# Three-layer relational graph network on one core: root product ahead of the relation products, count numbers packed and read later, x-row sums from tile 8

## The chip, the cores and the metric

The kernel runs on one core of a Trainium2 chip. The metric is the device time of one execution in microseconds (us), median of three runs. TensorE is called PE, VectorE DVE, ScalarE ACT, GpSimd POOL and SyncE SP.

## The reference

A graph of N = 6250 nodes with D = 256 features and E = 200000 edges, sorted by their target node `dst`, each with a source `src` and one of R = 8 relations. Three layers, then a residual and a layer norm, all in float32:

```python
def _rgcn_layer(x, W, root, bias, src, dst, seg):
    agg = jax.ops.segment_sum(x[src], seg, num_segments=N_REL * N_NODES)
    agg = agg.reshape(N_REL, N_NODES, -1)
    return jnp.einsum('rnd,rde->ne', agg, W) + x @ root + bias
seg = edge_type * N_NODES + dst
h = x
for l in range(N_LAYERS - 1):
    h = jax.nn.relu(_rgcn_layer(h, weights[l], roots[l], biases[l], src, dst, seg))
h = jax.nn.sigmoid(_rgcn_layer(h, weights[-1], roots[-1], biases[-1], src, dst, seg))
x = _layernorm(x + h)
```

`dst` is dense at the low nodes (6250 u^2 with u uniform), so the first nodes have far more edges than the last.

## The kernel before

**Tables.** Nodes lie in T = 49 tiles of 128. For each tile and layer the kernel makes y = h W for all eight relations (2048 columns) and the root product h @ root (256 columns), and stores them to the tables `ytab` and `rtab` in DRAM. A layer's sum for a tile of target nodes (a *window*) then gathers, for each chunk of 128 edges, the rows of `ytab` named by relation and source (POOL, an indirect DMA, L480, into a ring of 32 slots; the row numbers are written by ACT, L567 in the layers, L548 for x), and adds them into the bank `acc` by a matmul with a one-hot of the chunk's target nodes (PE, L1174; the one-hots by DVE, L869). Four chunks are a quad.

**Product tile.** On PE: two transposes (L1084, of x in the x stage, of h in the layers) into a bank of their own, `ps_t`; a copy to `h_t` in SBUF; then `products` (L1097 ff.): 16 matmuls of 512 columns (L1103) into four banks `ps_y`, each waiting until the bank's last content was copied (`y_taken`), and four matmul rows of the trace for the root (L1108), which share the first of these banks (`ps_root = ps_y[0][:, 0:D]`) and so wait until its y was copied. The float32 root product of two instructions shows as four rows of the trace, the 8 y instructions as 16. The copies to staging are ACT's in the x stage (`y_take`: L507 for y, L512 for the root, h_t L498) and DVE's in the layers (`empty_products`: L941 for y, L944 for the root; h_t L948). The stores are issued by ACT (L518, L523, in `next_store` y first).

**Stage x.** The tiles of x go through transposes and products first. The first 256 nodes, the heaviest, are not summed in layer 0 over `ytab`: rows of x itself are gathered and summed in XWINDOWS = 16 *x windows* of 16 nodes, between product tiles. `XPARTS` says how many product tiles lie in each x window, and FIRST_X = T - sum(XPARTS) is the first tile with them: tile 12. Before that, tiles 8 to 11 run in a loop of their own on PE, after the tables of the plan (where each window's chunks begin) were made.

**Count units.** For layers 1 and 2 the sums of the heavy nodes use a dense matrix of counts, which is built in layer 0, in *units*: PE opens a pair of banks (L1245), multiplies pairs of one-hots (L1238, made by DVE at L970 and L972), closes them (L1250), and DVE copies the counts out (`keep`, L985). Layer 0 has 47 *build windows* (kind "build"): 17 with four units and then 30 with two. Three numbers of each unit (first chunk column `lo`, number of pairs `many`, pairs before it `past`) are read from `bplan` into registers (L371), on DVE three a unit, on PE two; the window's own numbers are read from the plan (L341), four on DVE and three on PE. In layers 1 and 2 there are 28 "dense" windows, 19 "plain" windows and 2 "tile" windows a layer.

**One window on PE** (`item`): products of the tile s-2 for the next layer, transposes of h of tile s-1 (`transpose_h`, waits `h_ready` and `ht_copied`), the register reads (`count_units`, then inside `add_steps`), L1210 which opens `acc`, the units with the window's quads cut up between them, and L1218 which closes `acc`. **On DVE** (`one_hots`): the reads of the units (`count_units` is evaluated as an argument) and of the window, `before` (the last window's sum: L924, L926, L934 to h), the first quad's one-hots, `after_first` (`empty_products` and the copy of h_t), then the units' one-hots, the quads' one-hots and the units' `keep`.

## Time and profile before

| | |
|---|---|
| runs | 6322.22, 6320.25, 6314.99 us; median 6320.25 |
| profiled execution | 6320.99 us; span 6319.2 us |
| PE matmul, busy | 5102.1 us (81%) |
| PE weight load, busy | 3008.1 us (48%) |
| DVE, busy | 2244.6 us (36%) |
| ACT, busy | 506.8 us (8%) |
| POOL, busy | 3912.7 us (62%) |
| DMA | 974.12 MB, mean 154 GB/s |
| stage x | 0 to about 703 us |
| layer 0, windows with four units | 717 to 1802 us |
| layer 0, windows with two units | 1802 to 2931 us |
| layers 1 and 2 | to 6319 us |

The busy times are of each engine alone; register reads, semaphores and branches are not counted in them. In the page's chain of what ended last, PE has 45%, POOL 20% and "issue" (an engine waited for nothing that the profile shows) 18%.

### The profile page before, as it was taken

To read this page: it belongs to the slowest core of one execution; us is meant where nothing else is said; L and a number is where in the kernel's file an instruction comes from. 1 tells how busy PE (TensorE), PEld (TensorE's weight loads), DVE (VectorE), ACT (ScalarE), POOL (GpSimd) and SP (SyncE) were. 2 spreads that over 40 slices of the span, in tenths; PEclk is the share of its full clock that TensorE was granted. 3 is DMA by queue.
4 is the path that set the end of the run, shared out by engine and by line. 5 is a ranking of instruction groups with operands and counts; after the bars stand their busy time and mean duration, and the time that the engine had idled before them with its cause. 6 is when DMAs were issued, how large, how long until landed. Compare 5 with 4: busy or idle time off the path is not lost.

```text
span 6319.2 us, 96576 instructions
## 1 busy us (share of the span) xinstructions
PE 5102.1 (81%) x16394; PEld 3008.1 (48%) x16395; DVE 2244.6 (36%) x5168; ACT 506.8 (8%) x1506; POOL 3912.7 (62%) x4072
## 2 busy tenths in 40 slices
PE   7899877776777777777778999998876778889665
PEld 3555544343344444434445555555544444555444
DVE  4111455444444444443223333334432222232333
ACT  2222100000000000000000000000000011111111
POOL 0655676555455554443777766657767777677676
PEclk9999988888888878888889999999998889899877
DMA  4555344343344343333466667655545556567343
GB/s 153 183 173 162 117 126 152 119 138 126 119 133 149 112 141 121 122 129 112 141 183 184 205 193 217 207 180 161 168 146 158 151 176 183 168 207 213 106 121 109
DMA packets 619555, 974.12 MB, mean 154 GB/s; under 512 B 198081, under 2 KB 443469, under 8 KB 619469
## 3 DMA queue, kind: packets, MB, share of 16 engines
q0 software_dynamic: 195072, 532.94, 29.1%
q10 hardware_dynamic: 410036, 428.35, 20.3%
q1 hardware_dynamic: 14361, 11.84, 0.6%
q8 instruction: 35, 0.57, 0.0%
q14 instruction: 51, 0.42, 0.0%
HBM read 728.76 MB, written 244.03 MB: 154 GB/s over the span
## 4 chain that ended last, share of the span: by engine, by line
PE 45%; POOL 20%; issue 18%; DVEq 6%; DMA 4%; DVE 3%; ACTq 2%; ACT 1%; POOLq 0%; SPq 0%
PE bank L1174 20%; POOL gath L480 20%; PE bank L1103 8%; PE bank L1269 7%; PE bank L1238 4%; DVEq L371 3%; DMA gath<-ytab,rowslot 3%; PE bank L1108 2%; DVEq L341 2%; PE bank L1250 1%; PE bank L1245 1%; DMA gath<-in_x,rowslot 1%; ACTq L604 1%; ACTq L341 1%; PE bank L1084 1%
## 5 line engine op out<-in xcount | busy, mean ns | idle before, releaser
L480 POOL DMA_INDIRECT gath<-ytab,rowslot x3744 | 3605.5, 963 | 1994.3 <-issue 1091.1
L1174 PE MATMUL bank<-gath,hot 128*128 x9328 | 2588.0, 428 | 543.5 <-SPq L458 459.6
L1174 PEld LDWEIGHTS bank<-gath,hot 128*128 128x128 f32 x9328 | 1876.9, 211 | 1224.2 <-issue 955.3
L869 DVE SCALAR_TENSOR_TENSOR hot<-node_no,base,dst_t 128x256 f32<-128x256 f32 x2142 | 1024.4, 487 | 2172.6 <-PE bank L1174 2136.7
L1103 PE MATMUL bank<-w_sb,h_t 128*128 128x512 f32 x2352 | 1052.2, 601 | 15.8 <-DMA root_sb<-in_L_gnn_roots 6.9
L1269 PE MATMUL bank<-dense 128*128 128x512 f32 x1568 | 702.8, 603 | 33.3 <-DMA dense<-htab 33.3
L1103 PEld LDWEIGHTS bank<-w_sb,h_t 128*128 128x128 f32 x2352 | 442.1, 192 | 538.2 <-issue 517.4
L567 ACT COPY rowslot<-rows_t x936 | 181.0, 193 | 4721.5 <-PE bank L1174 3940.4
L480 POOL DMA_INDIRECT gath<-in_x,rowslot x320 | 304.4, 951 | 389.6 <-ACT rowslot L548 301.8
L1269 PEld LDWEIGHTS bank<-dense 128*128 128x128 f32 x1568 | 297.1, 193 | 383.5 <-issue 341.8
L1238 PE MATMUL bank<-key_hot,low_hot 128*128 x1136 | 317.0, 394 | 62.8 <-DVE key_hot L972 43.0
L924 DVE TENSOR_TENSOR s_sb<-bank,rin 128x256 f32<-128x256 f32 x147 | 62.4, 425 | 791.8 <-issue 495.2
L941 DVE COPY ystage<-bank 128x512 f32<-128x512 f32 x392 | 256.4, 685 | 214.4 <-PE bank L1103 213.2
L1108 PE MATMUL bank<-root_sb,h_t 128*128 128x256 f32 x588 | 177.5, 430 | 176.9 <-DVE ystage L941 174.9
L1210 PE MATMUL bank<-nought 1*128 1x256 bf16 x141 | 45.8, 325 | 324.1 <-issue 324.1
L972 DVE TENSOR_SCALAR key_hot<-iota,unit_key,key_t 128x784 f16 x568 | 280.0, 493 | 0.6 <-issue 0.5
L869 DVE SCALAR_TENSOR_TENSOR hot<-node_no,base,key_t 128x256 f32<-128x256 f32 x190 | 91.1, 486 | 461.1 <-PE bank L1174 412.8
L1108 PEld LDWEIGHTS bank<-root_sb,h_t 128*128 128x128 f32 x588 | 118.7, 210 | 274.0 <-DVE ystage L941 213.7
L1238 PEld LDWEIGHTS bank<-key_hot,low_hot 128*128 x1136 | 120.0, 109 | 266.3 <-issue 248.1
L1210 PEld LDWEIGHTS bank<-nought 1*128 1x128 bf16 x141 | 13.2, 94 | 373.5 <-issue 373.5
L970 DVE TENSOR_SCALAR low_hot<-iota,low_t 128x128 f16 x568 | 154.7, 272 | 28.2 <-issue 20.6
L985 DVE COPY dense<-bank 128x392 f32 (+1 forms) x256 | 132.6, 559 | 11.9 <-issue 8.9
(209 smaller groups left out, 1181.0 us busy)
## 6 DMA issues: line engine op xcount, KB each, us to landing
ytab<-ystage ACTq DMA_DIRECT2D x294, 512.0 KB
gath<-ytab,rowslot POOLq DMA_INDIRECT x3744
dense<-atab ACTq DMA_DIRECT2D x56, 1024.0 KB
atab<-dense ACTq DMA_DIRECT2D x64, 784.0 KB
dense<-atab ACTq DMA_DIRECT2D x56, 768.0 KB
dense<-htab ACTq DMA_DIRECT2D x56, 512.0 KB
dense<-htab ACTq DMA_DIRECT2D x56, 384.0 KB
rtab<-rstage ACTq DMA_DIRECT2D x147, 128.0 KB
```

The source lines that it names most:

```text
L341: return eng.value_load(plan[0:1, ds(t * PLAN + k, 1)], min_val=least, max_val=most)
L371: return eng.value_load(bplan[0:1, ds(u * BPLAN + k, 1)], min_val=least, max_val=most)
L480: pool.indirect_dma_start(out=gath[:, i, :], out_offset=None, in_=table, in_offset=bass.IndirectOffsetOnAxis(ap=rowslot[:, i:i + 1], axis= ...
L567: nc.scalar.copy(rowslot[:, ds((g & (PAIRS - 2)) * 2, 4)], rows_t[:, column((chunk + (g - first)) * 2, 4)]).then_inc(rows_ready, 1)
L869: V.scalar_tensor_tensor(hot[:, 2 * j:2 * j + 2, :], node_no[:, :].unsqueeze(1).broadcast_to([P, 2, P]), base[:, ds(row, 1)], given[:, col ...
L941: V.tensor_copy(ystage[:, k * COLS:(k + 1) * COLS], ps_y[k][:, :]).then_inc(y_taken, 1)
L972: V.tensor_scalar(flat(key_hot[:, ds(slot, 1), :]), iota_16[:, :], unit_key[:, ds(u, 1)], key_t[:, column(at, 1)], ALU.add, ALU.is_equal). ...
L1103: made = mm(ps_y[g][:, :], lhsT=h_t[:, i, k, :], rhs=w_sb[:, l, k, g * COLS:(g + 1) * COLS], start=(k == 0), stop=(k == KD - 1))
L1108: made = mm(ps_root, lhsT=h_t[:, i, k, :], rhs=root_sb[:, l, k, :], start=(k == 0), stop=(k == KD - 1))
L1174: made = mm(acc[:, 0:D], lhsT=hot[:, i, :], rhs=gath_flat[:, ds(of[i], D)], start=False, stop=False)
L1238: made = mm(ps_count[d][:, 0:COUNT], lhsT=flat(low_hot[:, ds(slot, 1), :]), rhs=flat(key_hot[:, ds(slot, 1), d * COUNT:(d + 1) * COUNT]), ...
L1269: made = mm(ps_agg[k][:, :].rearrange("p (g s) -> p g s", s=SEGS), lhsT=blk_h[part][:, i, k * P:(k + 1) * P], rhs=blk_a[part][:, :, i, :], ...
```

## The change

- The root product is computed first in `products`, into the bank that its own tile's transposes used (`ps_t[i]`), and waits for nothing but `ht_copied`; the y products keep their wait for `y_taken` only. The next transposes into that bank wait for `r_taken` (the root was copied out) instead of `ht_copied`.
- The copies and stores take the root first (ACT in the x stage, between the halves of y for its store; DVE and `next_store` in the layers).
- The plan of the units has two numbers instead of four: `lo` and `many` packed in one word (PACK = 10 bits), and `past`. `past` is read once a window and then summed in registers, so that a window reads 1 + units numbers on either engine.
- DVE reads these after the first quad's one-hots, the product copies and the copy of h_t (`units` is a function called after `after_first`), instead of before everything. PE reads the window's and the units' numbers directly behind the products, ahead of the transposes, instead of behind them.
- `XPARTS` has twelve entries of 2 and one of 1 instead of eight and five, so the x windows begin at tile 8; the PE loop over tiles 8 to 11 goes, and SP loads tiles 8 and 9 of x early (EARLY = 10) and only one more by itself.

```diff
-BPLAN = 4
+BPLAN = 2
+PACK = 10
-XPARTS = (8, 4, 4) + 8 * (2,) + 5 * (1,)
+XPARTS = (8, 4, 4) + 12 * (2,) + (1,)
-    EARLY = 8
+    EARLY = 10
-        ps_root = ps_y[0][:, 0:D]
+        ps_root = [bank[:, 0:D] for bank in ps_t]
...
-        def unit(eng, u, k, least, most):
-            return eng.value_load(bplan[0:1, ds(u * BPLAN + k, 1)], min_val=least, max_val=most)
+        def unit(eng, u):
+
+            word = eng.value_load(bplan[0:1, ds(u * BPLAN, 1)], min_val=1, max_val=CP << PACK)
+            return eng.snap((word >> PACK) << 1), eng.snap(word & ((1 << PACK) - 1))
+
+        def units_before(eng, u):
+            return eng.value_load(bplan[0:1, ds(u * BPLAN + 1, 1)], min_val=0, max_val=UNITS * CP)
...
-            with sp.Fori(EARLY, FIRST_X + 2, 2) as t:
-                for i in range(2):
-                    load_x(t, i)
-            load_x(FIRST_X + 2, 0)
+            load_x(EARLY, 0)
...
             def next_store(l, s, t):
                 n = (l + 1) * T + s
+                r_store(n, t, rtab[(l + 1) % 2])
                 for half in range(2):
                     y_store(n, t, half, ytab[(l + 1) % 2])
-                r_store(n, t, rtab[(l + 1) % 2])
...
-            def one_hots(l, t, before, after_first, builders=()):
+            def one_hots(l, t, before, after_first, units=None):
...
                 before()
                 quad(first, first, chunk, used, t, dst_t)
                 after_first()
+                builders = units() if units else ()
+                parts = max(1, len(builders))
...
             def empty_products(n):
+                dve.wait_ge(r_stored, n * 16)
+                dve.wait_ge(r_ready, n + 1)
+                V.tensor_copy(rstage[:, :], ps_root[0]).then_inc(r_taken, 1)
                 for half in range(2):
...
-                dve.wait_ge(r_stored, n * 16)
-                dve.wait_ge(r_ready, n + 1)
-                V.tensor_copy(rstage[:, :], ps_root).then_inc(r_taken, 1)
...
+                past = units_before(dve, w * BATCH)
                 units = []
                 for k in range(stages * BATCH):
                     u = w * BATCH + k if isinstance(w, int) else dve.snap(w * BATCH + k)
-                    units.append((u, unit(dve, u, 0, 0, C), unit(dve, u, 1, 1, CP), unit(dve, u, 2, 0, UNITS * CP)))
+                    chunk, many = unit(dve, u)
+                    units.append((u, chunk, many, past))
+                    past = dve.snap(past + many)
...
                 pe.wait_ge(x_in[i], 8 * (n - i) + 16)
                 if again:
-                    pe.wait_ge(ht_copied, n - 1)
+                    pe.wait_ge(r_taken, n - 1)
                 transposed(xin[:, i, :], i)
...
                 pe.wait_ge(ht_copied, n + 1)
-                if again:
-                    pe.wait_ge(r_taken, n)
+                for k in range(KD):
+                    made = mm(ps_root[i], lhsT=h_t[:, i, k, :], rhs=root_sb[:, l, k, :],
+                              start=(k == 0), stop=(k == KD - 1))
+                made.then_inc(r_ready, 1)
                 for g in range(YG):
...
-                pe.wait_ge(y_taken, n * YG + 1)
-                for k in range(KD):
-                    made = mm(ps_root, lhsT=h_t[:, i, k, :], rhs=root_sb[:, l, k, :],
-                              start=(k == 0), stop=(k == KD - 1))
-                made.then_inc(r_ready, 1)
...
             def transpose_h(l, s):
                 pe.wait_ge(h_ready, l * T + s + 1)
-                pe.wait_ge(ht_copied, (l + 1) * T + s)
+                pe.wait_ge(r_taken, (l + 1) * T + s)
                 transposed(h_sb, 0)
...
+                if kind != "tile":
+                    steps_here = steps_of(l, t)
+                if kind == "build":
+                    units = count_units(s, g)
```

PE in the looped build window with two units, from the root product to the opening of `acc`, before. `bplan` is the table of the units' numbers, `plan` the windows'; a TENSOR_LOAD reads a number into a register.

```order
L1108 MATMUL bank<-root_sb,h_t 128x256 [waits y_taken]
L1108 MATMUL bank<-root_sb,h_t 128x256
L1084 MATMUL bank<-ident,h_sb 128x128 [waits ht_copied,h_ready]
L1084 MATMUL bank<-ident,h_sb 128x128
L371 TENSOR_LOAD bplan
L371 ISA x2
L371 TENSOR_LOAD bplan
L371 ISA x2
L371 TENSOR_LOAD bplan
L371 ISA x2
L371 TENSOR_LOAD bplan
L371 ISA x2
```

Three reads of `plan` (L341) and L1210 follow. The same window with the change, from the last y product on; the root product (L1105, waits `ht_copied`) stands ahead of the y products (L1112).

```order
L1112 MATMUL bank<-w_sb,h_t 128x512
L342 TENSOR_LOAD plan
L342 ISA x2
L342 TENSOR_LOAD plan
L342 ISA x2
L342 TENSOR_LOAD plan
L342 ISA x2
L377 TENSOR_LOAD bplan
L377 ISA x2
L373 TENSOR_LOAD bplan
L373 ISA x2
L373 TENSOR_LOAD bplan
```

```order
L1091 MATMUL bank<-ident,h_sb 128x128 [waits r_taken,h_ready]
L1091 MATMUL bank<-ident,h_sb 128x128
L1209 MATMUL bank<-nought 128x256
L1247 MATMUL bank<-nought 128x392 [waits count_taken]
```

The four `bplan` reads became three, all six reads stand ahead of the transposes (now waiting for `r_taken`), and nothing stands between the transposes and the opening of `acc`.

DVE in the same window, before, behind six reads of `bplan` (L371) and four of `plan` (L341):

```order
L924 TENSOR_TENSOR s_sb<-bank,rin 128x256 [waits r_in,acc_ready]
L926 TENSOR_TENSOR z_sb<-s_sb,bias_all 128x256 [waits acc_taken]
L934 TENSOR_SCALAR h_sb<-z_sb 128x256 [waits h_stored,z_ready]
...
L941 COPY ystage<-bank 128x512 [waits y_ready,y_stored0]
L941 COPY ystage<-bank 128x512 [waits y_ready]
L941 COPY ystage<-bank 128x512 [waits y_ready,y_stored1]
L941 COPY ystage<-bank 128x512 [waits y_ready]
L944 COPY rstage<-bank 128x256 [waits r_ready,r_stored]
L948 COPY h_t<-bank 128x256 [waits xt_done]
L963 UNCONDITIONAL_BRANCH
```

and with the change, behind the four reads of `plan` alone:

```order
L943 COPY rstage<-bank 128x256 [waits r_ready,r_stored]
L948 COPY ystage<-bank 128x512 [waits y_ready,y_stored0]
L948 COPY ystage<-bank 128x512 [waits y_ready]
L948 COPY ystage<-bank 128x512 [waits y_ready,y_stored1]
L948 COPY ystage<-bank 128x512 [waits y_ready]
L952 COPY h_t<-bank 128x256 [waits xt_done]
L377 TENSOR_LOAD bplan
L377 ISA x2
L373 TENSOR_LOAD bplan
L373 ISA x2
L373 TENSOR_LOAD bplan
L373 ISA x2
```

The root's copy moved ahead of the y copies, and the reads of the units moved from the window's start to behind the copy of h_t, directly ahead of the count one-hots.

## Rows read from the trace of the kernel before

**Rows 1.** Table of stretches, all build windows of layer 0.
Columns: start:end, length, busy us (instructions) of each engine, granted PE clock as a share of full, DMA share, GB/s.

```profile
717.00:2931.00 2214.00, 1675.44 (x5647) 932.79 (x5645) 1009.66 (x2529) 58.93 (x305) 1195.50 (x1242) 0.84 0.39 127
```

**Rows 2.** Waits of PE, 717 to 1802 us, then 1802 to 2931 us.

```profile
PE bank L1108 <- DVE ystage L941: 105.8, 16, 6.9
PE bank L1210 <- issue: 102.7, 17, 6.2
...
PE bank L1210 <- issue: 163.5, 30, 6.9
PE bank L1108 <- DVE ystage L941: 69.1, 30, 3.2
```

**Rows 3.** Timeline of PE, a build window with two units.

```profile
2519.89 7.87 PE L1174 MATMUL bank<-gath,hot 128*128 x24
...
2535.47 0.28 PE L1218 MATMUL bank<-nought 1*128 1x256 bf16 x1
...
2545.24 1.13 PE L1108 MATMUL bank<-root_sb,h_t 128*128 128x256 f32 x4 [2.43 <-DVE ystage L941]
...
2552.69 0.39 PE L1210 MATMUL bank<-nought 1*128 1x256 bf16 x1 [6.10 <-issue]
...
2556.39 0.83 PE L1250 MATMUL bank<-nought 1*128 1x392 bf16 x2
```

**Rows 4.** Timeline of PE, a build window with four units.

```profile
970.03 0.28 PE L1218 MATMUL bank<-nought 1*128 1x256 bf16 x1
...
984.17 2.07 PE L1108 MATMUL bank<-root_sb,h_t 128*128 128x256 f32 x4 [6.79 <-DVE ystage L941]
...
992.88 0.39 PE L1210 MATMUL bank<-nought 1*128 1x256 bf16 x1 [6.22 <-issue]
...
997.89 0.75 PE L1250 MATMUL bank<-nought 1*128 1x392 bf16 x2
...
1011.88 6.08 PE L1174 MATMUL bank<-gath,hot 128*128 x24 [0.26 <-issue]
```

**Rows 5.** Timeline of DVE, the window of rows 3.

```profile
2542.14 0.42 DVE L924 TENSOR_TENSOR s_sb<-bank,rin 128x256 f32<-128x256 f32 x1 [7.01 <-issue]
...
2544.51 2.47 DVE L941 COPY ystage<-bank 128x512 f32<-128x512 f32 x4
```

**Rows 6.** The line of the unit reads, 969 to 1000 us.
Columns: line, queue, operation, count, ns of one (least/median/most), stretch of the starts.

```profile
L371 DVEq TENSOR_LOAD <-bplan x12: 299/302/324, 969.3 to 977.3; - x12
L371 PEldq TENSOR_LOAD <-bplan x8: 296/298/304, 984.6 to 989.9; - x8
```

**Rows 7.** Timeline of PE, then of DVE, a window of layer 1.

```profile
3250.59 0.28 PE L1218 MATMUL bank<-nought 1*128 1x256 bf16 x1
...
3270.65 0.38 PE L1084 MATMUL bank<-ident,h_sb 128*128 128x128 f32 x2
3270.96 0.28 PE L1210 MATMUL bank<-nought 1*128 1x256 bf16 x1
...
3252.66 0.42 DVE L924 TENSOR_TENSOR s_sb<-bank,rin 128x256 f32<-128x256 f32 x1 [3.33 <-issue]
```

**Rows 8.** Waits of PE, 4652 to 6319 us.

```profile
PE bank L1174 <- SPq L458: 280.3, 108, 6.8
```

**Rows 9.** Groups of POOL, 717 to 1167 us, then its waits, 1802 to 2931.

```profile
L480 POOL DMA_INDIRECT gath<-ytab,rowslot x324 | 312.3, 964 | 138.7 <-issue 94.1 <-ACT rowslot L567 44.6
...
POOL gath L480 <- ACT rowslot L567: 384.4, 57, 17.5
```

**Rows 10.** Timeline of PE in the x stage.

```profile
105.83 0.69 PE L1084 MATMUL bank<-ident,xin 128*128 128x128 f32 x2 [8.41 <-DMA xin<-in_x]
106.31 9.35 PE L1103 MATMUL bank<-w_sb,h_t 128*128 128x512 f32 x16
...
117.49 7.13 PE L1103 MATMUL bank<-w_sb,h_t 128*128 128x512 f32 x16 [0.74 <-ACT rstage L512]
...
629.60 3.62 PE L1174 MATMUL bank<-gath,hot 128*128 x8 [2.53 <-SPq L458]
```

More of the change, by code:

```diff
@@ L496, in h_t_copy, with y_take @@
                 if again:
-                    act.wait_ge(r_ready, n - 1)
+                    act.wait_ge(y_ready, (n - 1) * YG)
                 nc.scalar.copy(h_t[:, i, :, :].rearrange("p k m -> p (k m)"),
                                ps_t[i][:, 0:D]).then_inc(ht_copied, 1)
-            def y_take(n, again=True):
+            def y_take(n, i, again=True):
+                if again:
+                    act.wait_ge(r_stored, n * 16)
+                act.wait_ge(r_ready, n + 1)
+                nc.scalar.copy(rstage[:, :], ps_root[i]).then_inc(r_taken, 1)
                 for half in range(2):
@@ L508, in y_take @@
                     y_store(n, n, half, ytab[0])
-                if again:
-                    act.wait_ge(r_stored, n * 16)
-                act.wait_ge(r_ready, n + 1)
-                nc.scalar.copy(rstage[:, :], ps_root).then_inc(r_taken, 1)
-                r_store(n, n, rtab[0])
+                    if half == 0:
+                        r_store(n, n, rtab[0])
             def y_store(n, t, half, table):
@@ L526, in _ @@
             h_t_copy(0, 0, False)
-            y_take(0, False)
+            y_take(0, 0, False)
             h_t_copy(1, 1, False)
-            y_take(1)
+            y_take(1, 1)
             h_t_copy(2, 0)
@@ L532, in _ @@
                 h_t_copy(t + 1, 1)
-                y_take(t)
+                y_take(t, 0)
                 h_t_copy(t + 2, 0)
-                y_take(t + 1)
+                y_take(t + 1, 1)
             act.wait_ge(plan_in, 48)
@@ L555, in _ @@
                                       x[(n + 3) * P:(n + 3) * P + rows, :]).then_inc(x_in[(n + 3) % 2], 16)
-                    y_take(n)
+                    y_take(n, n % 2)
                     n += 1
@@ L851, in _ @@
             dve.wait_ge(sum_ready, 2)
-            V.tensor_scalar(bplan_c[:, 0:1], uv["lo"][:, :], 2.0, None, ALU.mult)
-            V.tensor_copy(bplan_c[:, 1:2], counts[:, 4:5])
-            V.tensor_tensor(bplan_c[:, 2:3], acc[:, 6:7], counts[:, 4:5], ALU.subtract)
+            V.scalar_tensor_tensor(bplan_c[:, 0:1], uv["lo"][:, :], float(1 << PACK), counts[:, 4:5], ALU.mult, ALU.add)
+            V.tensor_tensor(bplan_c[:, 1:2], acc[:, 6:7], counts[:, 4:5], ALU.subtract)
             rows_of(v, vi, 0, plan_c)
@@ L905, in one_hots @@
                 second = dve.snap(first + 2)
-                parts = max(1, len(builders))
                 before()
@@ L1019, in item @@
                 elif kind == "build":
-                    one_hots(l, t, before, after_first, count_units(s, g))
+                    one_hots(l, t, before, after_first, lambda: count_units(s, g))
                 else:
@@ L1096, in products @@
                 pe.wait_ge(ht_copied, n + 1)
-                if again:
-                    pe.wait_ge(r_taken, n)
+                for k in range(KD):
+                    made = mm(ps_root[i], lhsT=h_t[:, i, k, :], rhs=root_sb[:, l, k, :],
+                              start=(k == 0), stop=(k == KD - 1))
+                made.then_inc(r_ready, 1)
                 for g in range(YG):
@@ L1155, in _ @@
             products(7, 1, 0)
-            with pe.Fori(8, FIRST_X, 2) as t:
-                x_tile(t + 1, 1)
-                products(t, 0, 0)
-                x_tile(t + 2, 0)
-                products(t + 1, 1, 0)
             pe.wait_ge(plan_in, 48)
@@ L1203, in _, with steps_of, add_steps @@
             turn(XWINDOWS - 1)
-            def add_steps(l, t, builders=()):
+            def steps_of(l, t):
                 first, end, twice = planned(pe, t, 0), planned(pe, t, 1, 2), planned(pe, t, 3)
-                step = pe.snap(x_steps + steps * l + twice)
-                before = pe.snap(x_total + total * l + 2)
+                return first, end, pe.snap(x_steps + steps * l + twice), pe.snap(x_total + total * l + 2)
+            def add_steps(first, end, step, before, builders=()):
                 mm(acc[:, 0:D], lhsT=nought[0:1, 0:P], rhs=nought[0:1, 0:D], start=True, stop=False)
@@ L1223, in count_units @@
                     w = pe.snap(w)
+                past = units_before(pe, w * BATCH)
                 units = []
@@ L1226, in count_units @@
                     u = w * BATCH + k if isinstance(w, int) else pe.snap(w * BATCH + k)
-                    units.append((u, unit(pe, u, 1, 1, CP), unit(pe, u, 2, 0, UNITS * CP)))
+                    chunk, many = unit(pe, u)
+                    units.append((u, many, past))
+                    past = pe.snap(past + many)
                 def counted(k):
@@ L1314, in item @@
                 elif kind == "build":
-                    add_steps(l, t, count_units(s, g))
+                    add_steps(*steps_here, units)
                 else:
-                    add_steps(l, t)
+                    add_steps(*steps_here)
                 if kind == "dense":
```

## The prediction, made before the change was run

> **What bounds the kernel now.** I read the stages first (the table of stretches), then who TensorE (PE) waits for in each, then one window of either kind on PE and on VectorE (DVE). The forecast is made against the profiled execution, 6320.99 us, of which 6319.2 are its span; it stands 0.7 us over the median of the three runs.
>
> Layer 0 has 47 build windows: 17 with four count units (717 to 1802 us) and 30 with two (1802 to 2931 us). PE is busy for 1675 of these 2214 us, and GpSimd (POOL) for 1196 [rows 1]. Neither is saturated: something is handed back and forth. PE's waits say what: in the first stretch 105.8 us before the root product (L1108), released by DVE's copy of a bank, and 102.7 us before L1210, "issue", which is PE's own sequencer; in the second 69.1 and 163.5 us [rows 2]. Together that is 208.5 and 232.6 us, on the path, as nothing else of PE's runs in them.
>
> Now one window, time counted from T0, its predecessor's closing matmul (L1218). With two units T0 is 2535.47: the y products end near T0+7.3, the root product starts only at T0+9.8, L1210 follows after 6.10 us more at T0+17.2, and the first unit closes (L1250) at T0+20.9 [rows 3]. With four units T0 is 970.03, and the same points are T0+14.1, T0+22.9 and, 5.0 us behind L1210, T0+27.9 [rows 4]. DVE explains the first wait. It ends the last window's copies (L985) about T0, and adds the layer's sum (L924) only at T0+6.7 with two units [rows 5]: in between it reads numbers into registers, 4 of the window and 3 for each unit. A read takes 0.73 us from start to start on DVE (12 in a row start from 969.3 to 977.3) and 0.76 on PE (8 from 984.6 to 989.9) [rows 6]. PE's reads begin only when the root product, stuck on its wait, has gone: the second wait is a consequence of the first.
>
> In layers 1 and 2 there is no such wait before L1108. There PE waits for gathers, 280.3 us in the last stretch [rows 8]. Whatever PE or DVE gains there is not gained.
>
> **The root product first, and its wait.** It now writes the bank from which h_t was copied, so it needs nothing more than h_t. PE runs root, y products and transposes without a stop: 0.2 + 0.9 + 7.0 + 0.4, to T0+8.5. The wait at L1108 goes, and PE's reads no longer stand behind it. They are 3 of the window, 1 unit start and 2 or 4 packed words, 6 or 8 instead of 7 or 11, and issue right behind the y products: at most 8 x 0.76 = 6.1 us, under 8 us of queued matmuls. That reads really hide so is seen in layer 1, where L1210 follows the transposes at once although PE reads its 3 numbers between them [rows 7]. I cost them at nothing; without that cover they would cost up to 6 us a window.
>
> Here a rule speaks against the gain. By the first-wait reading above, a matmul that waits holds up the reads behind it: PE's first read of the window at 970 starts at 984.6, 0.4 us behind the root product's start [rows 4, 6]. The Trainium skill (Perfetto Trace Analysis, "Per-engine timelines", the TensorE case) has the instruction pushed into a wait queue and the sequencer free at once. By that rule the reads would have run during the wait already, and L1210's 266 us would have another cause that the new order leaves. By that rule, the trace disagrees as far as two waiting matmuls in a row go; it is the rival "reads stay" below.
>
> **DVE's numbers later.** Ahead of L924 only 4 reads are left. Six fewer reads take 4.4 us off, so L924 comes at T0+2.3 (in layer 1, with 4 reads, it comes 2.1 us after L1218 [rows 7]). 2.4 us later, as now [rows 5], DVE takes the root, T0+4.8 to T0+5.2, then the four y banks, the last when its product ends, T0+8.3. The copy of h_t, of the form and so the 0.42 us of L924 [rows 5], ends 0.4 us behind the transposes: T0+8.9. Only then does DVE read the units: 1 + 2 = 3 reads, 2.2 us, or 1 + 4 = 5 reads, 3.6 us, and 0.5 by my estimate for the register arithmetic of four units. **What is late next** is the count one-hots. Today up to four pairs wait ready when PE comes; now PE, ready at T0+9.4, waits for the first pair.
>
> With two units the first pair is ready at 8.9 + 2.2 + 0.3 + 1.0 = T0+12.4, and two turns of about 1.2 us end the unit at T0+14.9, against 20.9: 6.0 us. The idle taken away is 2.43 + 6.10 = 8.5, so the new lateness costs 2.5. With four units the first pair is ready at T0+14.0; three turns of about 1.5 us end the unit at T0+18.5, against 27.9: 9.4 us. Taken away are 6.79 + 6.22 us and 1.2 us of the root's and the transposes' slow pace (2.07 us instead of 1.03, at the 1.2 GHz level) = 14.2, so the lateness costs 4.8.
>
> Over the stretches: 208.5 + 16 x 1.2 - 17 x 4.8 = 146, and 232.6 - 30 x 2.5 = 158. From the first I take 5: windows 2 to 7 (717 to 1167 us) hold 324 gathers of 1.25 us, 405 of 450 us, and POOL stands still for only 44.6 us there [rows 9]. Their gains, about 1 + 5 + 4 x 9.4 = 44, use that up wholly, and some residue of each stall stays. Elsewhere POOL idles for rows 384.4 us in 30 windows [rows 9], 12.8 each, over the 6.0 taken. **Layer 0: 299 us.**
>
> The added wait: the transposes of h now wait until the root is taken (r_taken). Behind them on PE stand L1210 and the whole window; on DVE the copy of h_t. DVE takes the root at T0+5.2, PE asks at T0+8.1: 2.9 us of slack, so nothing.
>
> **X-row sums from tile 8.** Tile 8's input no longer queues behind the plan on SP: the 8.4 us wait at 105.83 goes, and with it the slow pace of tile 7's products (9.35 instead of 7.13 us): 10.6. The 0.74 us wait for ACT's copy of the root goes in four tiles: 3.0. PE's idle where the gathers start stays, 4 tiles earlier. Five x windows with one tile each become four with two and one with one; their stalls are like the 2.53 us at 629.6 [rows 10], and of their sum I estimate that 6 go, a half of five such. The plan comes ready earlier too, but its cover, the products, shrinks by the same. Together **20 us**. Bounds, since SP's loads of the weights of layers 1 and 2 still lie beside the first gathers of x: from -10 (gathers delayed once by a tile's 10 us) to +10.
>
> **Barriers.** Before layers 1 and 2 every y must be stored, and the last tile's y now ends 0.9 us later, behind its root: -2 us. Packing itself costs one VectorE instruction less: 0. The rest of layers 1 and 2: 0, bounds -10 to +10.
>
> Sum: 299 + 20 - 2 = 317, so 6320.99 - 317 = **6004 us**. Bounds of the lateness: were it nothing, 75 + 82 us more; were it twice as large, 157 less (5847 to 6161). I take my value because every link of it is a row, and hold a third of that width, +-50, as likely.
>
> **Rivals.** (1) *The clock comes back.* Each window has a stretch at 1.2 GHz: 24 gather matmuls take 7.87 us behind L1210 with two units, 6.08 elsewhere [rows 3, 4]. If PE's remaining pause (T0+9.4 to 12.4) no longer lowers the clock, 30 x 1.8 = 54 us more: 5950. Against it: in the x stage 2.53 us of idle sufficed for slow quads [rows 10]. The Trainium skill (TensorE: Matmul & The Clock Gate, "Why this matters for your kernels") asks for bursts without long pauses; taken alone it would side with 5950.
> (2) *DVE becomes the bound.* The lateness is larger, by 2 us with two units and 3 with four (reads slowed, as PE's are when DVE builds one-hots): 30 x 2 + 17 x 3 = 111 less: 6115. For it: DVE is now on the path from T0 to the end of the first unit.
> (3) *Reads stay.* PE still idles 6.1 us before L1210: with two units the unit ends at T0+18.5, 3.6 us x 30 lost, with four 0.4 x 17: 6119. Against it rows 7.
> (4) *The new wait bites: slower.* If DVE took the root later than T0+8.1, the transposes would wait in each of the 96 inner windows, layer 1 too. It ends slower once the root is taken later than T0+11.4 on average (3.3 x 96 = 317 us); at T0+12 it would be 6004 + 96 x 3.9 = 6378. DVE's root copy also waits for the store of the last root (r_stored). Against it: that store issues a window earlier, and L924 comes 2.1 us after L1218 where DVE reads 4 numbers [rows 7].
>
> **How the numbers follow.** Chances: forecast 0.65, (1) 0.13, (2) 0.12, (3) 0.05, (4) 0.02, and 0.03 for something between. The range 5930 to 6090 holds the forecast's own width and (1); (2) to (4) are left out. A measurement of this kernel tells about 0.2% (13 us) from no change. All cases but (4) lie more than 190 us below today's time: faster 0.97, same 0.01, slower 0.02.
>
> **What would show it.** Right: no wait before the root product; L1210 directly behind the transposes, with PE's reads inside the y products; before the first count matmul of each window a wait for DVE's key_hot of some 3 us with two units and 4.6 with four; 47 windows in about 1915 us instead of 2214; DVE's L924 near T0+2.3; first x gather near 115 instead of 162 us; layer 2 as long as before. Wrong: waits of PE for r_taken at the transposes, an "issue" wait before L1210 of several us, gathers ending windows 8 to 48, or a layer 1 of another length.

## The result, and the profile after

The changed kernel takes 6148.57 us (median of four runs, 6137.89 to 6165.71) against 6320.16: a ratio of 0.9732, 95% interval 0.9707 to 0.9758. It is faster, by 172 us; 316 were forecast, and the time lies outside the range of 5930 to 6090. The profiled execution took 6165.71 us (span 6163.6), the slowest of the four, 17 us over the median.

Where its 156 us came from, against the profiled execution of before (stages cut at the first matmul of a "tile" sum, and at L1217/L1218, which close `acc`):

| | before | after | measured | forecast |
|---|---|---|---|---|
| x stage, to the first such matmul | 703.1 | 686.1 | -17 | -20 |
| 47 build windows | 2211.1 | 2056.9 | -154 | -299 |
| layers 1 and 2 | 3388.2 | 3401.3 | +13 | -2 |

Between the first two rows lie the two "tile" sums, 16.8 us before and 19.3 after, so the rows add up to 158. Of the 154 us, the windows with four units gave 44 (forecast 141) and those with two 110 (forecast 158).

The table of stretches, the build windows of after (columns as in [rows 1]):

```profile
705.40:2762.30 2056.90, 1700.75 (x5628) 955.48 (x5626) 1024.76 (x2528) 58.82 (x304) 1198.26 (x1238) 0.86 0.42 136
```

PE is not less busy than before but more, 1700.8 against 1675.4 us, though its work is the same [rows 1]. Its waits there (us, times, longest):

```profile
PE bank L1240 <- DVE key_hot L979: 315.9, 255, 4.9
PE bank L1172 <- issue: 16.0, 54, 0.3
PE bank L1240 <- issue: 3.9, 22, 0.2
PE bank L1172 <- SPq L461: 2.7, 9, 0.3
```

Both waits of [rows 2], 441.1 us together, are gone. In their place stands one, for the count one-hots: 316 us, where before there were 43:

```profile
PE bank L1238 <- DVE key_hot L972: 43.0, 126, 0.7
```

About 200 of the 316 us stand ahead of the first pair of a window (4.8 us with four units, 4.0 with two; the forecast named 4.6 and some 3), the rest between the turns. The timeline of PE in the window of [rows 3]:

```profile
2404.53 0.28 PE L1217 MATMUL bank<-nought 1*128 1x256 bf16 x1
2404.74 1.13 PE L1105 MATMUL bank<-root_sb,h_t 128*128 128x256 f32 x4
2405.70 7.03 PE L1112 MATMUL bank<-w_sb,h_t 128*128 128x512 f32 x16
2412.57 0.38 PE L1091 MATMUL bank<-ident,h_sb 128*128 128x128 f32 x2
2412.88 0.28 PE L1209 MATMUL bank<-nought 1*128 1x256 bf16 x1
2413.00 0.49 PE L1247 MATMUL bank<-nought 1*128 1x392 bf16 x2
2417.77 1.49 PE L1240 MATMUL bank<-key_hot,low_hot 128*128 x4 [4.28 <-DVE key_hot L979]
2419.52 1.49 PE L1240 MATMUL bank<-key_hot,low_hot 128*128 x4 [0.27 <-DVE key_hot L979]
2420.94 0.83 PE L1252 MATMUL bank<-nought 1*128 1x392 bf16 x2
```

This much is as forecast: transposes at T0+8.0, L1209 directly behind them, no wait for `r_taken`. The first unit closes at T0+16.4, where 14.9 was forecast and 20.9 measured before. What the forecast had not is seen in a window with four units. PE again, from its second unit on:

```profile
1352.64 1.05 PE L1240 MATMUL bank<-key_hot,low_hot 128*128 x4 [0.26 <-DVE key_hot L979]
1354.36 1.04 PE L1240 MATMUL bank<-key_hot,low_hot 128*128 x4 [0.67 <-DVE key_hot L979]
...
1360.85 1.08 PE L1240 MATMUL bank<-key_hot,low_hot 128*128 x4 [0.18 <-issue]
1362.77 1.08 PE L1240 MATMUL bank<-key_hot,low_hot 128*128 x4 [0.85 <-DVE key_hot L979]
...
1369.56 1.02 PE L1240 MATMUL bank<-key_hot,low_hot 128*128 x4 [0.47 <-DVE key_hot L979]
1371.67 0.50 PE L1240 MATMUL bank<-key_hot,low_hot 128*128 x2 [1.09 <-DVE key_hot L979]
```

The wait in front of a unit's second turn grows from unit to unit: 0.67, 0.85, 1.09 us. The timeline of DVE beside it, the first one-hot of each turn (a turn is two pairs):

```profile
1351.74 0.24 DVE L977 TENSOR_SCALAR low_hot<-iota,low_t 128x128 f16 x1
...
1353.38 0.51 DVE L977 TENSOR_SCALAR low_hot<-iota,low_t 128x128 f16 x1 [0.45 <-PE bank L1240]
...
1359.89 0.25 DVE L977 TENSOR_SCALAR low_hot<-iota,low_t 128x128 f16 x1
...
1361.75 0.25 DVE L977 TENSOR_SCALAR low_hot<-iota,low_t 128x128 f16 x1 [0.62 <-PE bank L1240]
...
1368.59 0.25 DVE L977 TENSOR_SCALAR low_hot<-iota,low_t 128x128 f16 x1
...
1370.61 0.25 DVE L977 TENSOR_SCALAR low_hot<-iota,low_t 128x128 f16 x1 [0.80 <-PE bank L1240]
```

A turn takes 1.64, 1.86 and 2.02 us. The trace puts DVE's pause down to PE, but the same pause falls in the same place in every turn, and grows with the unit. Over all windows with four units the median turn of units 1 to 4 was 1.69, 1.28, 1.27, 1.26 us before, and is 1.75, 1.68, 1.85, 2.01; with two units it was 1.19 and 1.26 and is 1.75 and 1.64. The compiled order shows what is new in it. A turn of the fourth unit, first pair (before, L970 and L972; after, L977 and L979):

```
before                                       after
                                             L976 REGISTER_ALU x5
                                             L976 ISA
L970 REGISTER_ALU [waits hot_free]           L977 REGISTER_ALU [waits hot_free]
L970 ISA                                     L977 ISA x2
L970 REGISTER_ALU
L970 TENSOR_SCALAR low_hot<-iota,low_t       L977 TENSOR_SCALAR low_hot<-iota,low_t
```

In the third unit the first line has x3, in the second x1. The trace has the five between the two turns of the fourth unit above (least/median/most ns of one, stretch of the starts):

```profile
L976 DVEq ALU_OP  x5: 45/47/53, 1369.7 to 1370.0; - x5
```

`past = dve.snap(past + many)` reads as if it were worked out once a window, but what the loop holds is the expression: the packed words are masked and summed again in every turn, on PE as on DVE.

### The profile page after: what moved, and what is told of

It is laid out like the page before. It is cut to its first block, busy times and chain, and to the rows that moved or that the text cites. A ratio compares the mean times of both kernels' runs of the same rounds, so it can differ in the third digit from the quotient of the medians.

```text
span 6163.6 us, 96948 instructions
## 1 busy us (share of the span) xinstructions
PE 5118.0 (83%) x16394; PEld 3020.7 (49%) x16395; DVE 2258.0 (37%) x5167; ACT 506.8 (8%) x1506; POOL 3923.8 (64%) x4072
## 3 DMA queue, kind: packets, MB, share of 16 engines
q10 hardware_dynamic: 410612, 428.87, 20.9%
## 4 chain that ended last, share of the span: by engine, by line
PE 51%; POOL 20%; issue 14%; DMA 4%; DVEq 4%; DVE 4%; ACTq 3%; ACT 1%; POOLq 0%; SPq 0%
PE bank L1172 21%; POOL gath L483 20%; PE bank L1112 14%; PE bank L1271 8%; PE bank L1240 4%; DMA gath<-ytab,rowslot 3%; PE bank L1105 2%; DVE key_hot L979 2%; DVEq L373 1%; PE bank L1252 1%; DVEq L977 1%; ACTq L342 1%; ACTq L608 1%; DMA gath<-in_x,rowslot 1%; DVE low_hot L977 1%
## 5 line engine op out<-in xcount | busy, mean ns | idle before, releaser
L1172 PE MATMUL bank<-gath,hot 128*128 x9328 | 2635.5, 434 | 599.0 <-SPq L461 507.9
L1172 PEld LDWEIGHTS bank<-gath,hot 128*128 128x128 f32 x9328 | 1906.7, 214 | 1307.3 <-issue 1022.2
L1112 PE MATMUL bank<-w_sb,h_t 128*128 128x512 f32 x2352 | 1036.9, 594 | 0.0
L1112 PEld LDWEIGHTS bank<-w_sb,h_t 128*128 128x128 f32 x2352 | 449.3, 191 | 502.6 <-issue 481.6
L1240 PE MATMUL bank<-key_hot,low_hot 128*128 x1136 | 333.5, 402 | 328.0 <-DVE key_hot L979 315.9
L979 DVE TENSOR_SCALAR key_hot<-iota,unit_key,key_t 128x784 f16 x568 | 285.0, 502 | 0.0
L977 DVE TENSOR_SCALAR low_hot<-iota,low_t 128x128 f16 x568 | 151.5, 267 | 222.3 <-issue 154.4
L1105 PE MATMUL bank<-root_sb,h_t 128*128 128x256 f32 x588 | 165.8, 406 | 11.3 <-DMA root_sb<-in_L_gnn_roots 7.3
L514 ACT COPY ystage<-bank 128x512 f32<-128x512 f32 x196 | 114.9, 586 | 228.8 <-PE bank L1112 228.8
L1105 PEld LDWEIGHTS bank<-root_sb,h_t 128*128 128x128 f32 x588 | 106.2, 197 | 42.9 <-issue 14.7
L952 DVE COPY h_t<-bank 128x256 f32<-128x256 f32 x98 | 40.9, 417 | 179.2 <-PE bank L1091 179.2
```

The lines of the kernel that those rows point to most:

```text
L977: V.tensor_scalar(flat(low_hot[:, ds(slot, 1), :]), iota_16[:, 0:P], low_t[:, column(at, 1)], None, ALU.is_equal)
L979: V.tensor_scalar(flat(key_hot[:, ds(slot, 1), :]), iota_16[:, :], unit_key[:, ds(u, 1)], key_t[:, column(at, 1)], ALU.add, ALU.is_equal). ...
L1105: made = mm(ps_root[i], lhsT=h_t[:, i, k, :], rhs=root_sb[:, l, k, :], start=(k == 0), stop=(k == KD - 1))
L1112: made = mm(ps_y[g][:, :], lhsT=h_t[:, i, k, :], rhs=w_sb[:, l, k, g * COLS:(g + 1) * COLS], start=(k == 0), stop=(k == KD - 1))
L1172: made = mm(acc[:, 0:D], lhsT=hot[:, i, :], rhs=gath_flat[:, ds(of[i], D)], start=False, stop=False)
L1240: made = mm(ps_count[d][:, 0:COUNT], lhsT=flat(low_hot[:, ds(slot, 1), :]), rhs=flat(key_hot[:, ds(slot, 1), d * COUNT:(d + 1) * COUNT]), ...
```

## The experiments

Fourteen kernels, in four groups; each group had its own runs of the kernel before (6318.77, 6319.01, 6316.46 and 6309.36 us). Points of a window are means over windows 8 to 18 (four units) and 19 to 48 (two units) of the profiled execution, counted from T0 as in the prediction.

**held.** The values get registers of their own ahead of the loops, the sum on PE too (the same line with `pe`).

```diff
+        def held_in(eng, value, least, most):
+            reg = nc.alloc_register(eng.engine, nc.make_name("held", add_next_id=True))
+            eng.reg_mov(reg, value)
+            return eng.snap(reg, donate=True, min_val=least, max_val=most)
...
-            return eng.snap((word >> PACK) << 1), eng.snap(word & ((1 << PACK) - 1))
+            return held_in(eng, (word >> PACK) << 1, 0, 2 * CP), held_in(eng, word & ((1 << PACK) - 1), 1, (1 << PACK) - 1)
...
-                    past = dve.snap(past + many)
+                    past = held_in(dve, past + many, 0, UNITS * CP)
```

> The changed kernel with one edit: the unpacked words and the running sum are moved into registers of their own before the loops of pairs, so that a turn (two pairs of count one-hots) holds no more register instructions than before the change. Theory A (slow turns): the unpacking and the sum are worked out again in every turn, which takes DVE 1.64 to 2.01 us there instead of 1.19 to 1.28. A expects turns of 1.2 to 1.3 us again, PE's waits for key_hot down from 316 to 170 to 220 us, and 6000 to 6050 us. Theory B (late start): the shortfall against the forecast is the late first pair and the clock, the arithmetic hides behind PE. B expects the first pair and the waits where they are and 6130 to 6160 us.

6082.74 us, ratio to before 0.9621 (0.9605 to 0.9637): 66 us under the change. The turns of units 2 to 4 are back at 1.29, 1.29 and 1.28 us, those of the first unit are not (1.67 us with four units, 1.69 with two), and PE still waits 296 us for `key_hot`, since the moves stand ahead of the first pair: it comes at T0+13.4 and T0+15.5 instead of 13.0 and 13.8. The time lies outside both ranges. Theory B alone is out; of A the direction holds, not the 170 to 220 us.

**sum_held.** Only the sum is held, again on both engines.

```diff
-                    past = dve.snap(past + many)
+                    past = held_in(dve, past + many, 0, UNITS * CP)
```

> The kernel held, where only the running sum is moved into a register of its own and the words are unpacked as in the change. If the chain of sums is what makes the turns of units 2 to 4 grow (1.68, 1.85 and 2.01 us): their turns are alike and 1.3 to 1.5 us, and most of the 66 us that held gained are there, 6080 to 6105 us. If the unpacking is: the turns stay over 1.6 us and 6120 to 6150 us.

6031.91 us (0.9548; 0.9532 to 0.9564): 117 us under the change, 51 under held, more than either reading allowed. Turns of units 1 to 4: 1.48, 1.42, 1.29, 1.27 us; the chain of sums was the cause of their growth. That it was DVE's sum and not PE's is read from the waits: PE's own "issue" wait before count matmuls was 3.9 us in the change and is 7.5 here. With two units the turns are 1.49 and 1.60 us, the second hardly shorter than the change's 1.64; 100 of the 119 us that the build windows lost are in those with four units. In the trace, the window of four units answering to the one above:

```profile
1292.44 0.25 DVE L982 TENSOR_SCALAR low_hot<-iota,low_t 128x128 f16 x1
...
1293.82 0.26 DVE L982 TENSOR_SCALAR low_hot<-iota,low_t 128x128 f16 x1
...
1300.24 0.25 DVE L982 TENSOR_SCALAR low_hot<-iota,low_t 128x128 f16 x1
...
1301.50 0.25 DVE L982 TENSOR_SCALAR low_hot<-iota,low_t 128x128 f16 x1
```

1.38 and 1.26 us. The stretch of build windows of sum_held:

```profile
703.50:2641.10 1937.60, 1621.49 (x5629) 907.93 (x5627) 1019.96 (x2528) 58.80 (x304) 1192.06 (x1239) 0.90 0.44 144
```

and PE's largest wait in it:

```profile
PE bank L1245 <- DVE key_hot L984: 265.1, 199, 5.2
```

The wait is 51 us less than in the change (PE's idle time in all 40 us less), and PE's busy time 79 us less for the same matmuls, at a mean granted clock of 0.90 instead of 0.86. PE's pauses are paid twice: as idle, and at the lower level after them.

**loads3.** Three unpacked numbers a unit, at the change's places (BPLAN = 4, the table and `unit` of before).

> The changed kernel with the table of the units unpacked again (three reads a unit on DVE and two on PE, at their new places): 6 or 12 reads ahead of the first pair instead of 3 or 5, turns as before the change. A expects the first pair 2.2 us later with two units and 5.1 with four, and turns that give back 2.2 and 7.2 us a window: 6090 to 6150 us. B expects only the later first pair, 30 x 2.2 + 17 x 5.1 = 153 us: about 6300 us.

6229.07 us (0.9852; 0.9835 to 0.9868), between the two theories: first pair at T0+15.6 and T0+20.3, 2.6 and 6.5 us later than in the change, 30 x 2.6 + 17 x 6.5 = 188 us, of which the shorter turns (1.25 to 1.5 us) gave 108 back. Held says the same: 42 us of later pairs, 66 gained, so 108 for the turns. Both 108 are what is left over, not measured by themselves.

**root_only.** Root first, its bank, waits, copies and stores; all else as before.

> The kernel before with the root product first, its bank and its waits alone; numbers and x windows as before. If a matmul that waits holds the reads behind it: the transposes wait for DVE, whose sum stays at T0+6.7 or T0+11.1, and PE's 7 or 11 reads follow them, L1210's match at T0+15 and T0+22.3 instead of 17.2 and 22.8: 2.2 x 30 + 0.5 x 17 and 3 in the x stage, about 6240 us. If reads run while a matmul waits: L1210 directly behind the transposes, 6 to 8 us less a window: about 5990 us.

6301.62 us (0.9969; 0.9956 to 0.9981): 17 us, and some 60 over what the first reading expected (L1210 comes at T0+16.3 with two units, not at 15). The two readings of a waiting matmul part here, and the trace decides. PE in the window of [rows 3]:

```profile
2531.52 0.41 PE L1086 MATMUL bank<-ident,h_sb 128*128 128x128 f32 x2 [1.37 <-DVE rstage L941]
2538.51 0.39 PE L1210 MATMUL bank<-nought 1*128 1x256 bf16 x1 [6.58 <-issue]
```

and its reads of the units there, by line:

```profile
L372 PEldq TENSOR_LOAD <-bplan x4: 302/316/638, 2531.7 to 2534.1; - x4
```

The first read starts 0.2 us behind the transposes that waited, none during the wait. The wait for the root became one for DVE's copy of it, and the reads' 6.6 us came back whole. By the Trainium skill (Perfetto Trace Analysis, "Per-engine timelines") the sequencer should have been free during that wait; by that rule, this trace disagrees.

**numbers_only.** The change without its root part: the root product last, in the first y bank, with the old waits, copies and stores.

> The changed kernel with the root product last again, in the first y bank, with its old waits, copies and stores; numbers late and packed, x windows from tile 8. If the wait before the root product was only DVE's late sum: L924's match stays at T0+2.3, the first y bank is copied at T0+5.4, before PE asks at T0+7.3, no wait comes back, the copy of h_t ends 0.3 to 0.7 us later and the x stage is 3 to 5 us longer: 6155 to 6185 us. If the root's move is what frees PE: the wait at the root returns, 2 to 4 us a window, 6240 to 6340 us.

6300.09 us (0.9972; 0.9959 to 0.9986), 19 us; the first reading fails. Its first half is right: L924's match comes at T0+2.3, and nothing waits at the root product. But its reads do. PE in that window (T0 is 2508.50):

```profile
2515.68 1.03 PE L1114 MATMUL bank<-root_sb,h_t 128*128 128x256 f32 x4
2520.12 0.41 PE L1090 MATMUL bank<-ident,h_sb 128*128 128x128 f32 x2 [3.42 <-issue]
```

and its reads of the window's numbers, by line:

```profile
L342 PEldq TENSOR_LOAD <-plan x3: 302/307/580, 2514.1 to 2515.6; - x3
```

They start at T0+5.6, when DVE copies the first y bank, for which the root instruction waits ahead of them. In the change they start at T0+0.9:

```profile
L342 PEldq TENSOR_LOAD <-plan x3: 299/302/309, 2405.4 to 2406.9; - x3
```

So neither half of the change does much alone (17 and 19 us, the latter with the x windows' part, which took 15 us off the x stage in this trace) and both together 172: PE's reads must have no late wait ahead of them, and DVE's sum must not come much later than PE needs it. How early that is, early_after shows below.

**pe_behind.** PE's reads behind the transposes again.

> The changed kernel with PE's reads of the window's and the units' numbers behind the transposes, as before. By the forecast's reading the sequencer runs ahead of the queued y products, and is held only by the transposes' wait for h and r_taken, which end about T0+5 to T0+8: the reads then follow, 6 or 8 x 0.76 us, L1209's match comes at T0+11 to T0+14 instead of T0+8.4, and of it only what passes the first pair (T0+13.0 and T0+13.8) counts: 0 to 1 us a window, 6150 to 6195 us. If PE's place of reads carries the gain: L1209's match at T0+14 and more, and over 6250 us.

6147.90 us (0.9729; 0.9713 to 0.9745): the change's time. L1209 comes at T0+10.7 and T0+11.5 instead of 8.4, still ahead of the first pair at 13.0 and 13.8. This part of the change is worth nothing while DVE is the later one.

**x12.** XPARTS, EARLY, SP's loads and PE's loop of before.

> The changed kernel with XPARTS, EARLY, SP's loads and PE's loop of tiles 8 to 11 as before. Both theories: the x stage 17 us longer, layers 0 to 2 the same: 6155 to 6170 us. Rival: the x stage gains nothing by itself and the first windows of layer 0, which wait for gathers, take it back: 6149 us.

6168.47 us (0.9758; 0.9742 to 0.9775), 20 us over the change. Its trace shows 7.4 us of that in the x stage (the first "tile" matmul at 693.5 instead of 686.1; 703.1 before): 9.6 of the 17 us came with the root's new place. The other 13 us are not in the x stage, and since the change's own four runs spread over 28 us, I leave them open. The traces do not have them: there x12's windows with four units take 1017 us where the change's take 1039, and those with two 1030 instead of 1019, though the loops hold the same instructions. A difference of some 20 us between two kernels here need not be the edit's own; the 17 and 19 us above are of that size, the 117 and 182 us below are not.

**lazy.** held, where DVE reads a unit's numbers when it comes to its pairs.

```diff
+                read = {0: (*unit(dve, units[0]), units_before(dve, w * BATCH))}
                 def hots(k):
+                    if k:
+                        read[k] = (*unit(dve, u), held_in(dve, read[k - 1][2] + read[k - 1][1], 0, UNITS * CP))
```

> The kernel held (6082.7 us), where DVE reads the numbers of a unit only when it comes to its pairs: 2 reads ahead of the first pair instead of 3 or 5, the others behind the first unit. If the late first pair is on the path (theory A's remainder): the first pair 1.0 us earlier with two units and 3.1 with four, 30 x 1.0 + 17 x 3.1 = 83 us less, from which the reads moved behind the first unit may take some: 6000 to 6040 us. If DVE is on the path through the whole window, the reads cost the same in their new places: 6070 to 6090 us.

6156.72 us (0.9754; 0.9736 to 0.9772), a miss on the wrong side: 74 us over held. The first pair did come at T0+11.9 in both kinds, 1.5 and 3.6 us earlier. But a read between two units stands behind `keep` and ahead of pairs that PE waits for, and the turns became 1.46 to 1.48 us in units 2 to 4, with the same instructions as in held. The traces show why: in held DVE's sequencer forms the next numbers while the engine still runs `keep`, and is 0.22 us further when the second unit's first one-hot starts; in lazy the read has used up that lead. DVE is on the path through the whole window, not up to the first unit's end.

**mid1.** lazy, its first two reads between the second and the third copy of a y bank.

```diff
                         V.tensor_copy(ystage[:, k * COLS:(k + 1) * COLS], ps_y[k][:, :]).then_inc(y_taken, 1)
+                        if k == MIDDLE and between:
+                            between()
```

> The kernel lazy, with the first unit's 2 reads between the second and the third copy of a y bank, where DVE waits for PE anyway: the first pair another 1.5 us earlier in all 47 windows, if PE waits for it: 60 to 75 us under lazy, 5930 to 5975 us. If the clock or the gathers are the bound by then: 0 to 30 us under lazy.

6012.29 us (0.9515; 0.9500 to 0.9531): 144 us under lazy, twice what was expected, though over the 5930 to 5975 us, which counted on a faster lazy. The first pair came only 1.8 us earlier (T0+10.1), 47 x 1.8 = 85 us; PE's busy time fell with it by 74 us, as in sum_held.

**early_after.** DVE's reads ahead of the last window's sum again, all else as in the change.

```diff
+                builders = units() if units else ()
                 before()
                 quad(first, first, chunk, used, t, dst_t)
                 after_first()
-                builders = units() if units else ()
```

> The changed kernel with DVE's reads of the units (packed, 3 or 5) ahead of the last window's sum again, as before the change; root first and PE's reads as in the change. The sum comes 2.2 us later with two units and 3.6 to 4.5 with four, the root is copied at T0+7.3 and T0+9, so the transposes (T0+8.0) wait only with four units. If the first pair is on the path: it comes 1.5 to 2 us earlier than in the change, 45 to 90 us less: 6060 to 6100 us. If DVE's late reads were what the change needed, as my forecast had it: the transposes wait and 6150 to 6220 us.

6014.16 us (0.9521; 0.9505 to 0.9537): undoing this part of the change gains 134 us, more than either reading allowed. The sum comes at T0+4.5 and T0+6.1, the transposes wait 11.4 us in all, the first pair is at T0+10.8 and T0+12.4, and the first unit's turns are 1.11 us: DVE reads while PE makes products, where the change has it read while PE waits. So a sum at T0+4.5 or T0+6.1 is early enough once the root product is first and PE's reads stand ahead of the transposes; the change did not need the later place of DVE's reads. How much of its gain needed fewer reads, and how much PE's reads ahead of the transposes, no run separates.

**early_held.** held with the reads at that place.

> The kernel held (6082.7 us) with DVE's reads ahead of the last window's sum: with the turns short again, and the first pair at T0+11 to T0+12 instead of T0+13.4 and T0+15.5. If both costs (turns and first pair) add up: 6082.7 - 53 - 42, 5980 to 6020 us. If they hide each other: 6050 to 6085 us.

5965.29 us (0.9448; 0.9432 to 0.9464), below both bounds expected.

**mid_all.** held with all reads between the y copies.

> The kernel held with all reads of the units (3 or 5) between the second and the third copy of a y bank: the first pair about 2 us earlier than in held in either kind of window, and no read between two units, unlike mid1 (6012.3 us). If DVE is on the path in the whole window: 47 x 2 = 94 us under held, 5975 to 6005 us, under mid1. If only the first pair counts: later than mid1's, 6020 to 6050 us.

5918.65 us (0.9369; 0.9354 to 0.9385), 164 us under held, below what either reading allowed.

**mid_after** and **mid_sum.** The change and sum_held, with all reads at that place. Still open was how the shortfall divides into turns and place.

> The changed kernel with one edit: DVE reads the units' numbers (packed, 3 or 5, as in the change) between the second and the third copy of a y bank. If the slow turns and the late first pair are two separate costs of the change that add up: early_after took 134 us off, and here the sum of the last window is not put off, so the transposes do not wait: 6148.6 - 150, 5985 to 6015 us, and mid_sum another 90 to 120 us below. If with the slow turns DVE is busy enough to hide the place of its reads: 6015 to 6050 us.

> The kernel sum_held (6031.9 us) with its reads between the second and the third copy of a y bank. If the costs add up: as mid_all against held (164 us), less what held's reads were longer: 5880 to 5910 us, below mid_all (5918.7 us), since fewer moves stand ahead of the first pair. If the gathers and the turns bound the windows by now (PE waited 62 us for gathers in mid_all): 5910 to 5925 us.

mid_after: 5966.93 us (0.9458; 0.9442 to 0.9474), better than expected; mid_sum: 5880.69 us (0.9312; 0.9296 to 0.9329), at the expected end, the fastest of all, 6.9% under the kernel before. The four corners:

| | reads behind the copies | reads between the y copies |
|---|---|---|
| sum in the turns | 6148.6 | 5966.9 |
| sum held | 6031.9 | 5880.7 |

117 and 182 us, together 268: they share about 30 us. (By the ratios, each to its own group's kernel before, the three are 116, 173 and 265 us, and the share is 24.) mid_sum's PE in that window (T0 2176.62):

```profile
2184.97 0.28 PE L1219 MATMUL bank<-nought 1*128 1x256 bf16 x1
2185.09 0.49 PE L1257 MATMUL bank<-nought 1*128 1x392 bf16 x2
2186.71 1.04 PE L1250 MATMUL bank<-key_hot,low_hot 128*128 x4 [1.12 <-DVE key_hot L987]
```

and its stretch of build windows:

```profile
702.50:2485.60 1783.10, 1572.77 (x5629) 889.97 (x5627) 1011.17 (x2528) 58.80 (x304) 1191.50 (x1238) 0.95 0.48 157
```

The pause is 1.12 us instead of 4.28, and PE's busy time 1573 us at a clock of 0.95, 128 us less than in the change for the same work. Its largest wait there:

```profile
PE bank L1250 <- DVE key_hot L987: 141.4, 213, 2.7
```

## Why the prediction was wrong

- **The root product and its wait**: right. The wait at the root is gone, L1209 stands directly behind the transposes, DVE takes the root at T0+5.0 (forecast 5.2), and the transposes never wait for `r_taken`. That PE's reads stand behind a matmul that waits, on which this rested, root_only and numbers_only show.
- **DVE's numbers later**: its times hold. The sum comes at T0+2.3 (forecast 2.3), the first pair's matmul at T0+13.0 and T0+13.8 (forecast 12.4 and 14.0). That is 30 x 0.6 - 17 x 0.2 = 15 us. The 0.6 us are slower reads: 22 of the 90 reads of unit numbers in the windows with two units took over 0.6 us instead of 0.31, 15 us in all. One of them is in the window of [rows 3]:

```profile
L373 DVEq TENSOR_LOAD <-bplan x2: 308/675/1042, 2414.0 to 2414.7; - x2
```

With the reads earlier (early_held, mid_sum) none of them is that long; why they are here was not tried.
- **"Packing itself costs one VectorE instruction less: 0"** is the step that failed. I costed the packed word where it is made and where it is read, and not where it is used. The sum, repeated in each turn, is worth 117 us (sum_held), in the traces as 40 us less idle of PE (51 less for `key_hot`) and 79 us less busy, at the higher clock. The compiled order shows it, in the rows behind those that I quoted of it. With that one line mended, 6031.9 us lie inside the range of 5930 to 6090, 28 us over the forecast. Part of that nearness is luck: PE is idle there for 316 us of the build windows, where the forecast's terms leave 259 (539 before, less 280), and busy for 1621 where they leave 1653 (1672.5 before, less 19), since the clock gave something back that the forecast had put at nothing. In the change itself it was 356 and 1701, 97 and 48 us over.
- **The end of the path** was a second gap: the forecast followed a window to the end of its first unit. DVE is on the path in units 2 to 4 too (lazy), which is where the slow turns cost most: the windows with four units lost 100 of these us, those with two 19. Of the windows with two units 29 us of the shortfall stay in sum_held, whose turns there are 1.49 and 1.60 us against the forecast's 1.2.
- **X stage**: 17 us, forecast 20, but the split was wrong and the nearness is luck. The root's new place alone took 7.9 us off the stage (it ends at 695.2 in root_only), where the forecast has 3; the x windows and loads alone took 15.1 (688.0 in numbers_only), where it has 16.6; and the two overlap by 6, which it has not. The 13 us in layers 1 and 2 are not explained; in the profiled executions of the fourteen other kernels these layers take 3383 to 3400 us, with no order by what was changed, so 13 us is about what one execution differs from another.
- **Rivals**: (3), the reads that stay, gave 6119 and (2), DVE as the bound, 6115, the nearest to the time. Of (3) nothing happened, as L1209 follows the transposes at once. (2) names the right engine with another mechanism: mostly register instructions in the turns, and only 15 us of slower reads. (1), the clock coming back, did not happen in the change: its first gathers behind a pause still run at 1.2 GHz (8.00 us for 24 in the window at 1326). Most of it came in mid_sum, where the pause fell to 1.1 us and the mean clock rose to 0.95.
- The lateness, which the forecast accepted at 157 us in all, was the largest cost of the change: 134 us come back when DVE reads ahead of the sum as before (early_after), and 182 when it reads in a pause that it has anyway (mid_after).

## What to carry to other kernels

A value formed from other register values may be formed again at each use: before costing a packed or running number at nothing, read the loop body in the compiled order, and count its register instructions by the iterations, when the engine that runs it feeds the bottleneck. Ask of every register read which pause of its engine it could lie in; DVE's reads moved from one hand-off onto the next cost 134 us against leaving them, and moved into DVE's own wait gained 182. And a path must be followed through the whole window, not up to the point where the edit's effect is first felt.

## What the runs showed of the hardware

- A register instruction on DVE is recorded with about 0.04 us, but its successor starts 0.07 to 0.09 us after it; two more in a turn made it 0.17 us longer (1.68, 1.85, 2.01 us). The Trainium skill (Perfetto Trace Analysis, "Sequencer-only Instruction (DRAIN, etc)") has a part of each such instruction outside what the profiler reports. By that rule, the trace agrees.
- The same instructions can take different times in another kernel. The second unit's turn takes 1.26 us in held and 1.48 in lazy; that is the sequencer's lead of 0.22 us at its start. In windows with two units, x12 has turns of 1.54 and 1.90 us where the change has 1.75 and 1.64, with the same loops; for the first unit's turn the extra time lies in gaps between register instructions (0.31 instead of 0.18 us between the starts of two of them). What sets these gaps was not tried.
- PE's short pauses cost nearly as much in clock as in idle: from the change to mid_sum its waits for `key_hot` fell by 174 us (316 to 141) and its busy time by 128.
